# Layers 0 and 1 of a perceiver: chunk boundary and preparation in another order, twelve chunks written out

**Trace summary.** One profiled execution on the slowest core, in us unless ns is written; L12 is line 12 of the kernel. 1 busy time (PEld: TensorE's weight loads), 2 busy tenths in 40 slices (PEclk: granted clock), 3 DMA queues, 4 the chain that ended last, 5 costly groups with the idle time before them and its releaser, 6 DMA issues. The chain is left out here.

```text
span 3432.1 us, 84090 instructions
## 1 busy us (share of the span) xinstructions
PE 2799.4 (82%) x32394; PEld 2166.1 (63%) x32394; DVE 2230.0 (65%) x3882; ACT 1920.7 (56%) x2960; POOL 1204.9 (35%) x1353
## 2 busy tenths in 40 slices
PE   6887878885788888888567774499999999999995
PEld 4666666663466666666423563287878787878874
DVE  6766767664566767767332585577777777777773
ACT  2665656662165666656400381176767676767772
POOL 3756657561256656656201230311111111111110
PEclk8998999996599999989689885599999999999997
DMA  2000000001000000000188451100000000000002
GB/s 105 23 12 23 12 23 23 12 2 46 32 13 23 12 23 23 12 23 2 52 326 331 133 171 68 32 13 13 13 14 13 13 13 13 13 13 13 2 2 80
DMA packets 33148, 153.39 MB, mean 45 GB/s; under 512 B 3328, under 2 KB 3584, under 8 KB 27392
## 3 DMA queue, kind: packets, MB, share of 16 engines
q1 hardware_dynamic: 30720, 141.63, 11.5%
q0 software_dynamic: 2048, 6.29, 0.6%
HBM read 147.78 MB, written 0.13 MB: 43 GB/s over the span
## 5 line engine op out<-in xcount | busy, mean ns | idle before, releaser
L1124 DVE TENSOR_TENSOR l3x_plo<-l3x_p,l3x_phi 128x512 f16<-128x512 f32 x392 | 290.6, 741 | 119.6 <-ACT l3x_phi L985 114.5
L307 POOL TENSOR_TENSOR l0x_plo<-l0x_p,l0x_phi 128x1024 f16<-128x1024 f32 x98 | 225.6, 2302 | 244.5 <-ACT l0x_phi L405 244.4
L307 POOL TENSOR_TENSOR l1x_plo<-l1x_p,l1x_phi 128x1024 f16<-128x1024 f32 x98 | 221.7, 2262 | 239.2 <-ACT l1x_phi L405 239.1
L984 ACT ACTIVATE l3x_p<-psum,l3x_unscale 128x512 f32<-128x512 f32 x392 | 269.3, 687 | 42.6 <-PE psum L1279 37.6
L877 POOL TENSOR_TENSOR l3x_negated<-l3x_shift,l3x_maxima 128x4 f32<-128x4 f32 x56 | 33.0, 590 | 716.7 <-DVE l3x_maxima L1110 716.7
L985 ACT ACTIVATE l3x_phi<-psum,l3x_unscale 128x512 f16<-128x512 f32 x392 | 267.3, 682 | 0.0
L404 ACT ACTIVATE l0x_p<-psum 128x1024 f32<-128x1024 f32 x196 | 201.2, 1027 | 112.2 <-PE psum L658 80.4
L404 ACT ACTIVATE l1x_p<-psum 128x1024 f32<-128x1024 f32 x196 | 201.2, 1027 | 107.4 <-PE psum L658 76.0
L497 DVE TENSOR_REDUCE l0x_maxima<-psum 128x1 f32<-128x448 f32 x448 | 248.0, 617 | 19.6 <-DVE l0x_vrest L486 13.5
L497 DVE TENSOR_REDUCE l1x_maxima<-psum 128x1 f32<-128x448 f32 x448 | 247.8, 617 | 18.6 <-DVE l1x_vrest L486 13.1
L1106 DVE TENSOR_REDUCE l3x_maxima<-psum 128x1 f32<-128x448 f32 x448 | 256.6, 614 | 0.3 <-PE psum L1253 0.2
(11 more groups left out here) (826 smaller groups left out, 9849.4 us busy)
## 6 DMA issues: line engine op xcount, KB each, us to landing
l1f_up<-w_up SPq DMA_DIRECT2D x32, 1024.0 KB, 11.5
l1f_down<-w_down SPq DMA_DIRECT2D x32, 512.0 KB, 10.5
l0x_ctx<-ctxT SPq DMA_DIRECT2D x14, 896.0 KB, 4.7
l1x_ctx<-ctxT SPq DMA_DIRECT2D x14, 896.0 KB, 4.7
l2x_ctx<-ctxT SPq DMA_DIRECT2D x28, 448.0 KB, 4.1
l2x_ctx<-ctx SPq DMA_DIRECT2D x28, 448.0 KB, 3.5
l3x_ctx<-ctxT SPq DMA_DIRECT2D x14, 896.0 KB, 4.7
l3f_w<-mlps SPq DMA_DIRECT2D x3, 2180.0 KB, 8.4
```

Of the source, the lines that this page charges most:

```text
L307: nc.gpsimd.tensor_tensor(plo[:, at % 2, UW:2 * UW], p32[:, 1], phi[:, at % 2, UW:2 * UW], ALU.subtract).then_inc(plo_pool, 1)
L984: nc.scalar.activation(shape(p32[:, at % 2]), src, ACT.Exp, scale=unscale[:, g:g + 1])
L1124: nc.vector.tensor_tensor(plo[:, at % 2], p32[:, at % 2], phi[:, at % 2], ALU.subtract).then_inc(plo_ready, 1)
```

**Starting point.**

| | us |
|---|---|
| time, median of 3 (lowest, highest) | 3432.34 (3430.48, 3435.28) |
| the profiled execution's own time | 3433.92 |
| span of its profile | 3432.1 |
| TensorE (PE) busy | 2799.4 |
| VectorE (DVE) busy | 2230.0 |
| ScalarE (ACT) busy | 1920.7 |
| GpSimd (POOL) busy | 1204.9 |
| one turn of the loop in layer 0 (two chunks) | 107.6 |

**Task.**

```python
def _L0_xattn_ref(x1, x2, Wq, bq, Wk, bk, Wv, bv, Wo, bo):
    NUM_HEADS, HEAD_DIM = 16, 16                  # x1: 128 x 256, x2: 12544 x 256
    Q = split_heads(x1 @ Wq + bq, SQ)
    K = split_heads(x2 @ Wk + bk, SK)
    V = split_heads(x2 @ Wv + bv, SK)
    scores = jnp.einsum('bhqd,bhkd->bhqk', Q, K) / jnp.sqrt(jnp.asarray(HEAD_DIM, Q.dtype))
    attn = jax.nn.softmax(scores, axis=-1)
    ctx = jnp.einsum('bhqk,bhkd->bhqd', attn, V)
    ctx = ctx.transpose(0, 2, 1, 3).reshape(B, SQ, D_MODEL)
    return ctx @ Wo + bo

x = x + _L0_xattn_ref(_layernorm(x, axis=-1), ctx_1024, ...)
...
x = x + _L1_xattn_ref(_layernorm(x, axis=-1), ctx_1024, ...)
```

**Modification.**

- `TOPS` goes from 5, 6, 6, 6, 5, 4, 0 to 6, 6, 6, 6, 6, 2, 0 products in the seven slots.
- GpSimd does `step_max` in slot 5, ahead of the low part of the last probabilities and of the value parts of slot 6; it stood in slot 6 behind both. `fall`, which only the factor for the sums needs, goes from first to last in it.
- The loop body holds twelve chunks and runs once, where it held two and ran six times. The number of instructions executed for chunks stays the same.
- Preparation: the high parts of the key and value weights are made by ScalarE instead of VectorE; VectorE makes the low part of the first chunk (`clo`), which GpSimd made. TensorE waits for the query at the first `top` instead of ahead of the third key block. One memset goes from GpSimd to VectorE.

```diff
--- before.py
+++ after.py
@@ -168,13 +168,14 @@
     nc = core.nc
     heads, dh = 16, 16
     per = heads // DT
-    LOOPS = NCH // 2
+    BODY = 12
+    LOOPS = (NCH - 2) // BODY
     VW = 3 * dh + 1
     AW = 2 * dh + 1
     UW = per * P
     ACC, RING0, RINGS = 4, 5, 3
     FIRST = name == "l0x"
-    TOPS = (5, 6, 6, 6, 5, 4, 0)
+    TOPS = (6, 6, 6, 6, 6, 2, 0)
     PMAX = 2 * heads
     LAST = TPC - 1
 
@@ -240,11 +241,11 @@
         columns = lambda k: mcols[:].rearrange("p (u j) (r n) -> p u r j n", u=2, r=2)[:, :, :, :, k]
         ps = core.psum
         ident = core.ident()
-        (ones_ready, weights_split, q_in_psum, q_ready, hi_ready, lo_ready, ctx_seen, k_in_psum, khi_ready,
+        (ones_ready, weights_upper, weights_split, q_in_psum, q_ready, hi_ready, lo_ready, ctx_seen, k_in_psum, khi_ready,
          v_in_psum, v1_ready, rest_ready, v2_ready, v_ready, top_in_psum, ring_free, top_ready, max_step, columns_ready,
          shift_in_psum, fall_ready, keep_ready, acc_scaled, acc_free, st_full, phi_ready, plo_ready, plo_pool,
          pv_done, o_ready, oT_in_psum, oT_ready, y_in_psum, chain_sem, pool_chain, ctx_in) = s.signals(
-            "ones_ready weights_split q_in_psum q_ready hi_ready lo_ready ctx_seen k_in_psum khi_ready "
+            "ones_ready weights_upper weights_split q_in_psum q_ready hi_ready lo_ready ctx_seen k_in_psum khi_ready "
             "v_in_psum v1_ready rest_ready v2_ready v_ready top_in_psum ring_free top_ready max_step columns_ready "
             "shift_in_psum fall_ready keep_ready acc_scaled acc_free st_full phi_ready plo_ready plo_pool "
             "pv_done o_ready oT_in_psum oT_ready y_in_psum chain_sem pool_chain ctx_in")
@@ -254,7 +255,7 @@
 
         def count(i, per_step, extra):
 
-            return i * (2 * per_step) + extra
+            return i * (BODY * per_step) + extra
 
         def tile(st, t):
 
@@ -281,11 +282,10 @@
             pool.sem_inc(acc_free, 1)
             chain(nc.gpsimd.memset(mcols[:], 0.0))
             chain(nc.gpsimd.memset(acc[:], 0.0))
-            chain(nc.gpsimd.memset(maxima[:], -3.0e38))
 
             def lower(i, c, k):
 
-                pool.wait_ge(hi_ready, i * (4 * DT) + (2 * (DT * c + k) + 2))
+                pool.wait_ge(hi_ready, count(i, 2 * DT, 2 * (DT * c + k) + 2))
                 nc.gpsimd.tensor_tensor(clo[:, c % 2, k], ctxb[:, k], chi[:, c % 2, k].bitcast(F32),
                                         ALU.subtract).then_inc(lo_ready, 1)
 
@@ -313,7 +313,6 @@
                 at = count(i, 4, 4 * st)
                 old, new = maxima[:, b, :, 2], maxima[:, 1 - b, :, 2]
                 pool.wait_ge(top_ready, count(i, 1, st + 1))
-                nc.gpsimd.tensor_tensor(fall[:, b], old, new, ALU.subtract).then_inc(fall_ready, 1)
                 nc.gpsimd.tensor_tensor(negated[:], core.shift_row(heads), new, ALU.subtract).then_inc(max_step, 1)
                 if st > 0:
                     pool.wait_ge(shift_in_psum, count(i, 2, 2 * st))
@@ -329,6 +328,7 @@
                 pool.wait_ge(max_step, at + 4)
                 nc.gpsimd.tensor_tensor(columns(2), by_rows(rest[:]), columns(1),
                                         ALU.subtract).then_inc(columns_ready, 1)
+                nc.gpsimd.tensor_tensor(fall[:, b], old, new, ALU.subtract).then_inc(fall_ready, 1)
 
             def acc_scale(i, st):
 
@@ -344,22 +344,21 @@
                         value_parts(i, st + 1, t)
                     if loads and t in (2, 4):
                         lower(i, st + 2, t // 2 - 1)
+                    if t == LAST - 1 and more:
+                        step_max(i, st + 1)
                     if t == LAST and more:
-                        step_max(i, st + 1)
                         prob_rest(i, st + 1, 0)
                     elif st >= 0 and t < LAST:
                         prob_rest(i, st, t + 1)
                     if t == 1 and st >= 0:
                         acc_scale(i, st)
 
-            for k in range(DT):
-                lower(0, 0, k)
             slots(0, -1, True, True)
-            with pool.Fori(0, LOOPS - 1) as i:
-                for st in range(2):
+            with pool.Fori(0, LOOPS) as i:
+                for st in range(BODY):
                     slots(i, st, True, True)
             for st in range(2):
-                slots(LOOPS - 1, st, st == 0, False)
+                slots(LOOPS, st, st == 0, False)
 
         @block.scalar
         def _(act):
@@ -368,7 +367,7 @@
             def upper(i, c, n):
 
                 k, cols = n // 2, slice((n % 2) * BLK, (n % 2 + 1) * BLK)
-                act.wait_ge(ctx_in, i * 32 + 16 * (c + 1))
+                act.wait_ge(ctx_in, count(i, 16, 16 * (c + 1)))
                 if c > 1:
                     act.wait_ge(v_in_psum, count(i, TPC, TPC * (c - 1)))
                 nc.scalar.activation(chi[:, c % 2, k, cols], ctxb[:, k, cols], ACT.Copy).then_inc(hi_ready, 1)
@@ -423,34 +422,38 @@
                     if t == LAST and more2:
                         key(i, st + 2, 1)
 
+            for hi, w in ((wkh, wk), (wvh, wv)):
+                for k in range(DT):
+                    nc.scalar.activation(hi[:, k], w(0, k), ACT.Copy).then_inc(weights_upper, 1)
             for n in range(2 * DT):
                 upper(0, 0, n)
             key(0, 0, 0)
             key(0, 0, 1)
             slots(0, -1, True, True, True)
-            with act.Fori(0, LOOPS - 1) as i:
-                for st in range(2):
+            with act.Fori(0, LOOPS) as i:
+                for st in range(BODY):
                     slots(i, st, True, True, True)
             for st in range(2):
-                slots(LOOPS - 1, st, st == 0, False, False)
+                slots(LOOPS, st, st == 0, False, False)
 
         @block.vector
         def _(dve):
             chain = Chain(dve, chain_sem)
             chain(nc.vector.memset(onesb[:], 1.0))
             nc.vector.tensor_copy(identb[:], ident).then_inc(ones_ready, 1)
+            chain(nc.vector.memset(maxima[:], -3.0e38))
             chain(nc.vector.memset(v[:, :, :, :, dh:dh + 1].rearrange("p a t h w -> p (a t h) w"), 1.0))
             norm.vector(dve, chain)
 
             for n, (hi, lo, w) in enumerate(((wkh, wkl, wk), (wvh, wvl, wv))):
+                dve.wait_ge(weights_upper, DT * (n + 1))
                 for k in range(DT):
-                    last = split(nc, hi[:, k], lo[:, k], w(0, k), chain)
-                    if k + 1 < DT:
-                        chain(last)
-                    elif n == 0:
-                        last.then_inc(weights_split, 1)
-                        dve.wait_ge(weights_split, 1)
-            last.then_inc(weights_split, 1)
+                    nc.vector.tensor_tensor(lo[:, k], w(0, k), hi[:, k].bitcast(F32),
+                                            ALU.subtract).then_inc(weights_split, 1)
+            for k in range(DT):
+                dve.wait_ge(hi_ready, 2 * k + 2)
+                nc.vector.tensor_tensor(clo[:, 0, k], ctxb[:, k], chi[:, 0, k].bitcast(F32),
+                                        ALU.subtract).then_inc(lo_ready, 1)
             dve.wait_ge(q_in_psum, 1)
             for k in range(DT):
                 last = nc.vector.tensor_scalar(qT[:, k, :], ps[:, 4, k * P:(k + 1) * P], bq(0, k), scale, ALU.add,
@@ -525,8 +528,8 @@
 
             def seen(i, c, k):
 
-                dve.wait_ge(ctx_in, i * 32 + 16 * (c + 1))
-                return nc.vector.tensor_reduce(ctx_tops[:, bass.ds(i * (2 * DT) + (DT * c + k), 1)], ctxb[:, k], AX.X,
+                dve.wait_ge(ctx_in, count(i, 16, 16 * (c + 1)))
+                return nc.vector.tensor_reduce(ctx_tops[:, bass.ds(i * (BODY * DT) + (DT * c + k), 1)], ctxb[:, k], AX.X,
                                                ALU.max, apply_absolute_value=True)
 
             def slots(i, st, more, more2, loads):
@@ -560,11 +563,11 @@
             key_rest(0, 0, 0)
             key_rest(0, 0, 1)
             slots(0, -1, True, True, True)
-            with dve.Fori(0, LOOPS - 1) as i:
-                for st in range(2):
+            with dve.Fori(0, LOOPS) as i:
+                for st in range(BODY):
                     slots(i, st, True, True, True)
             for st in range(2):
-                slots(LOOPS - 1, st, st == 0, False, False)
+                slots(LOOPS, st, st == 0, False, False)
 
             if FIRST:
                 dve.wait_ge(ctx_seen, NCH * DT)
@@ -693,8 +696,12 @@
                     groups3 = halves(t) if more else ((), (), ())
                     if t < 2 and more:
                         key(i, st + 1, t + 2)
+                    if st < 0 and t == 0:
+                        pe.wait_ge(weights_split, 2 * DT)
                     if more:
                         value(i, st + 1, t)
+                    if st < 0 and t == 0:
+                        pe.wait_ge(q_ready, 1)
                     if t == LAST and more:
                         shift(i, st + 1)
```

(10 more changed lines are left out.)

**Estimate beforehand.** TensorE was taken to set the pace in the attention of layers 0 and 1, busy 88.9 of 107.6 us per loop turn. The sum was 3432 - 135 - 28 - 20 = 3249 us, range 3212 to 3296.

**Outcome.** Run time went down by 4.7%.

The changed kernel takes 3271.34 us (median; 3260.93 to 3279.88) against 3432.81 us (3430.48 to 3435.28) of the kernel before in the same series: ratio 0.9528, 95% interval 0.9500 to 0.9557. The execution that was profiled took 3272.3 us, with a span of 3270.4 us.

The account below looks back on a forecast made before the run.

Parts of the forecast that it names:

- 135 us for the pause at 26 boundaries: Chunk boundaries of layers 0 and 1: TensorE's wait for GpSimd's maxima columns goes, about 5.2 us at each, 135 us.
- 28 us for the loop's back edges: Attention loop: a back edge costs 2.8 us; with the body run once five go in each layer, 28 us.
- 20 us for clock and preparation: Higher granted clock in the loop and shorter preparation, less some delay given back: 20 us gain, an estimate no row fixes.
- 5.2 us per boundary: Chunk boundary: columns stand 1.7 us after the maxima, just as TensorE comes free, so about 5.2 us go.
- a possible cost: Slots 0 and 4 carry one more maximum each, giving back some of the gain; no separate size stated.
- The rival, twelve written-out chunks that are fetched too slowly: Attention chunks: slow fetch costs every chunk more than is saved, for instance 8 us against 7, about 3458 us; slower 0.02.

**Why the prediction was right in direction and range, and 22 us too low.**

The prediction was 3249 us (3212 to 3296), made of 135 us for the pause at 26 boundaries, 28 us for the loop's back edges, and 20 us for clock and preparation. Measured were 3271 us, 161 us less than before.

**The main cause.** GpSimd prepares the columns of maxima before, not behind, the low part of the last probabilities and the value parts of the last slot, and TensorE (PE) waits 2.1 us instead of 5.2 us for them at each boundary (146.5 us in 28 waits before, 59.1 us after). With that one call (`step_max`) put back in its old place and all the rest of the change kept, the kernel took 3377.6 us, 106 us more, and the wait was back at 5.6 us on average (155.6 us in 28).

**The step that failed: 5.2 us per boundary.** The prediction had the whole wait of 5.2 us gone. It set the columns at the moment of the maxima plus 1.7 us, the length of GpSimd's chain in the old trace. That has two assumptions in it, that GpSimd is free when the maxima come and that its operations take as long as before. Neither held. In a boundary of layer 0 after the change GpSimd was still at the value parts and began 1.43 us after the maxima, and the chain from there to TensorE's start took 2.65 us instead of 1.7, because its first operation ran beside VectorE's low part of the probabilities (`plo`) and took 1.21 us in place of 0.23. The maxima stand 1.8 us before TensorE runs out of work: 1.43 + 2.65 - 1.80 = 2.28 us, which is the wait in the trace. In layer 1 it is the value part ahead that is stretched (0.67 to 1.53 us): GpSimd begins 2.29 us after the maxima, its chain takes 1.67, and the wait is 2.16. With the call moved ahead of the value parts the late start was gone (0.10 us), one operation of the chain was still stretched, the wait was 0.84 us, and the kernel took 3201.6 us. So the late start was the larger part of what the prediction missed. The waits fell by 87 us where 135 were forecast. Part of this stood in the old timeline of the same boundary, at which the maxima came at 165.13 us:

```profile
164.78 0.68 POOL L300 TENSOR_TENSOR l0x_v<-l0x_vrest,l0x_v 128x256 bf16<-128x256 f32 x1
...
166.06 1.22 DVE L515 TENSOR_TENSOR l0x_plo<-l0x_p,l0x_phi 128x1024 f16<-128x1024 f32 x1
```

GpSimd was free 0.33 us after the maxima (164.78 + 0.68), and VectorE's `plo` lay right where the moved chain would run. The other 1.1 us of lateness in layer 0 come from the new spreading of the maxima, which has them ready earlier than GpSimd can take them; with the old spreading put back the lateness was 0.36 us.

On "the shared port pair" of VectorE and GpSimd, the Trainium skill (SBUF — State Buffer, section "SBUF: two separate sides") states that it is an exclusive lock: when a VectorE operation has two inputs in SBUF and the one of GpSimd reads SBUF, whichever starts first holds it for the whole instruction and the other is blocked. By that rule a 0.23 us operation that starts behind VectorE's `plo` has to last until `plo` ends, and the trace agrees: `plo` began at 343.66 us and ended at 345.31, GpSimd's operation began at 344.18 and ended at 345.39.

**The term that was too small: 28 us for the back edges.** With the chunks written out and the old order, the kernel took 3390.1 us, 45 us less than before. In the old trace PE stood still for 1.9 to 2.3 us behind a back edge, and half a turn was 3.3 us (layer 0) or 4.0 us (layer 1) longer with it than without, 37 us for ten of them. The prediction took 2.8 us from one pair of boundaries of layer 0 and did not look at layer 1. Of the remaining 8 us some 5 are in the chunks of layer 0 without a back edge, which went from 52.1 to 51.2 us as well; why is not shown. More register instructions for the waits are not it: with the new order and a loop of two chunks TensorE's sequencer has 3202 of them in place of 1548, and the distances without a back edge were 47.2 us, against 47.6 us with all written out. What the loop is worth depends on the rest: with the loop of two chunks put back into the changed kernel the median was 60 us higher, though the one execution of it that was profiled was only 32 us higher.

The Trainium skill (Runtime: NRT & Kernel Launch, section "Instruction fetch mechanics") states that a taken branch to a target outside the window of fetched instructions stalls until it is fetched. The pause of about 2.1 us behind the back edge fits that; no run here tells the fetch from another cost of the branch.

**The clock.** It was forecast to rise with the pause gone, and it rose, from 0.91 to 0.95 of full in nine chunks of layer 0. It did not rise all the way: the pause of 2.1 to 2.3 us that was left was followed, at 23 of 24 boundaries (all but the first and the last of each layer), by matmuls at the lower level (0.57 us in place of 0.36). With the pause cut to 0.84 us there was none of that in nine chunks, and the clock stood at 1.00. So the remaining wait is paid more than twice: taking about 1.4 us off it gave 3.2 us per chunk.

**Preparation and the rest.** Undoing the preparation moved the first boundaries by 9 us in sum, and the time by 12 us. The new distribution of the maxima over the slots, which the prediction listed as a possible cost, brought nothing: with the old one put back the kernel took 3246 us, 25 us less than with the new one, though the intervals of the two ratios overlap at the edge, so that the loss is likely and not certain. In layer 0 earlier maxima were void, as GpSimd was not ready for them, and the wait was twice as long (30.3 against 14.5 us in 14). In layer 1 the wait was the same with either (28.8 and 29.3 us); what the old one gains there goes with the clock. No run joins the old distribution with the call ahead of the value parts.

**The sum.** Step by step from the old kernel to the new one: 45 us for the loop, 12 us for preparation, spreading of the maxima and `fall` together, 106 us for the place of the columns. That this makes 163 us against 161 measured proves nothing, as each step starts where the one before ends. Set against the prediction's terms: the waits for the columns fell by 87 us, where 135 were forecast (48 too many); the loop gave 45, where 28 were forecast (17 too few); what is left, 161 - 87 - 45 = 29 us, stands for the clock, the preparation and all the rest, where 20 were forecast (9 too few). The errors partly cancelled, and the closeness of 3249 to 3271 is in that part luck. The rival, twelve written-out chunks that are fetched too slowly, did not happen: the distances were 45 to 49 us in every chunk, where they had been 49 to 56.

**What to carry to other kernels.**

When a call is moved earlier in an engine's program, take its new start as the later of its input and of the moment at which that engine has finished what now stands ahead of it, and check which instruction of VectorE runs beside it if the engine is GpSimd. Making the input earlier than the engine can take it brings nothing and can cost. A pause of TensorE, where it sets the pace, can have a second price, the matmuls behind it at the lower clock; here the last 1.4 us of a repeated pause were worth 3.2 us.

**What was not expected of the hardware.**

- A GpSimd operation of 16 elements per partition went from 0.23 to 1.21 us beside a VectorE operation with two SBUF inputs. In layer 0 the chain of columns in slot 5 had one such operation in each arrangement tried, a different one each time (medians of 1.21, 1.14 and 1.14 us).
- Behind a pause of 2.28 us matmuls fell to the lower of the two clock levels (1.2 and 2.4 GHz), behind one of 0.84 us they did not. The length of the pause alone does not decide it: in layer 1 one boundary with a pause of 2.16 us was followed by matmuls that stayed at 0.36 us; with the old spreading of the maxima this held for four of twelve pauses of 2.27 us; and with the call at its earliest place the second boundary of layer 0, a pause of 0.87 us, was followed by matmuls at 0.57 us.
- A back edge of a loop of two chunks cost PE 1.9 to 2.3 us of standstill and the chunk 3 to 4 us in all.
- The kernel with the new order and the loop of two ran once at 3304.5 us and four times at 3331 to 3335 us, with mean clocks of 0.910 and 0.895 to 0.898. Why is open.
